# A gated cross-attention and mixture-of-experts block: gathers set among the sends, shared products split, two jobs of the start reordered

## The edit

In PRE the transposes of the rows' second half (h 2 and h 3) come ahead of the second values (v 1). The load of Wkv is issued by SyncE, ahead of x, and no longer by ScalarE behind the context. The up product of `shared_up(0)` comes after the last tile's projection and the logits of tiles 4 and 5, and that of `shared_up(3)` after `positions(1)`. GpSimd issues nine gathers before the first send, where it issued eight, and no gather is left for after the sends: gather 15 goes out between sends 6 and 7.

```diff
--- before.py
+++ after.py
@@ -272,8 +272,7 @@
         NIDENT, NEPS = 2, 3
         NCONST = 25
         NSENT = 9
-        AHEAD = 8
-        HELD = 2
+        AHEAD = 9
         COH_STEP = 2
         PARTS = [(0, 2), (2, 4), (4, 6), (6, NC)]
 
@@ -281,11 +280,11 @@
         PRE = [(("ctx",), "act", 1), (("wkv",), "dve", 0), (("k", 0, 0), "act", 2), (("k", 0, 1), "act", 3),
                (("k", 1, 0), "dve", 4), (("k", 1, 1), "dve", 5), (("wq",), "act", 6), (("h", 0), "dve", 1),
                (("h", 1), "dve", 4), (("v", 0, 0), "act", 7), (("v", 0, 1), "act", 0), (("q", 0, 0), "dve", 5),
-               (("q", 0, 1), "dve", 6), (("wout",), "dve", 7), (("gate",), "act", 4), (("v", 1, 0), "dve", 2),
-               (("v", 1, 1), "act", 3), (("h", 2), "act", 4), (("h", 3), "act", 5), (("q", 1, 0), "dve", 4),
+               (("q", 0, 1), "dve", 6), (("wout",), "dve", 7), (("gate",), "act", 4), (("h", 2), "act", 4),
+               (("h", 3), "act", 5), (("v", 1, 0), "dve", 2), (("v", 1, 1), "act", 3), (("q", 1, 0), "dve", 4),
                (("q", 1, 1), "dve", 5)]
         JOBS = [job for job, _, _ in PRE]
-        LATE = JOBS.index(("v", 1, 0))
+        LATE = JOBS.index(("h", 2))
         LAST = len(PRE) - 1
 
         def wait_pre(eng, n):
@@ -346,6 +345,7 @@
 
         @block.sync
         def _(sp):
+            sp.dma_start(wkv_sb[:, :, 0, :], wkv.rearrange("(c p) l -> p c l", p=P)).then_inc(wkv_in, 16)
             x_v = x.rearrange("(t two) s c -> (two s) t c", two=2)
             for half in range(2):
                 t0, t1 = half * NT // 2, (half + 1) * NT // 2
@@ -509,10 +509,8 @@
                 gather(i)
             for i in range(NSENT):
                 send(i)
-                if AHEAD + i < NPAIR - HELD:
+                if AHEAD + i < NPAIR:
                     gather(AHEAD + i)
-            for i in range(NPAIR - HELD, NPAIR):
-                gather(i)
 
 
         @block.tensor
@@ -828,25 +826,26 @@
                 if first:
                     transpose_h2(0, 3)
                     logits(0, 0, MAXR)
-            shared_up(0)
+            shared_up(0, (0,))
             transpose_attn(NT - 1)
             out_projection(NT - 1)
             positions(0)
             transpose_h2(1, 0)
             transpose_h2(1, 1)
             logits(1, 0, 2)
-            shared_up(1, (0,))
+            shared_up(0, (1,))
             transpose_h2(1, 2)
             transpose_h2(1, 3)
             logits(1, 2, MAXR)
-            shared_up(1, (1,))
+            shared_up(1)
             shared_up(2)
             entries(0)
             base_counts()
             clear_acc(0)
             clear_acc(1)
-            shared_up(3)
+            shared_up(3, (0,))
             positions(1)
+            shared_up(3, (1,))
             for t in range(3):
                 shared_down(t)
             entries(1)
@@ -926,7 +925,6 @@
             ctx_v = ctx.rearrange("(t two) s c -> two s t c", two=2)
             for two in range(2):
                 act.dma_start(ctx_sb[two * BP:(two + 1) * BP, :, :], ctx_v[two, 0:BP]).then_inc(ctx_in, 16)
-            act.dma_start(wkv_sb[:, :, 0, :], wkv.rearrange("(c p) l -> p c l", p=P)).then_inc(wkv_in, 16)
             act.dma_start(g_sb[:, 0:1], g_xattn.partition_broadcast(P)).then_inc(g_in, 16)
             act.dma_start(g_sb[:, 1:2], g_ffn.partition_broadcast(P)).then_inc(g_in, 16)
             act.dma_start(wq_sb, wq.rearrange("(c p) n -> p c n", p=P)).then_inc(wq_in, 16)
@@ -971,7 +969,7 @@
             guess_rstd(1, NT // 2, NT, 2)
             copy_mine(JOBS.index(("wq",)), JOBS.index(("v", 0, 1)))
             normalise_half(1)
-            copy_mine(JOBS.index(("gate",)), JOBS.index(("h", 3)))
+            copy_mine(JOBS.index(("gate",)), JOBS.index(("v", 1, 1)))
 
             def normalise_x1(n):
```

## What the kernel has to compute

```python
x = x + tanh(g_xattn) * xattn(layernorm(x), ctx, Wq, Wkv_expand, Wout)   # 16 heads of 16, causal
x = x + tanh(g_ffn) * ffn(layernorm(x), ...)

# ffn, per token row:
scores = sigmoid(x @ gate_w.T)                     # 32 experts in 4 groups
# the 2 best groups by (scores + bias), then the 4 best experts in them; weights scores / sum * 2
pos = (cumsum(oh, axis=0) * oh).sum(-1) - 1        # slot of the token with its expert, 64 slots each
h = silu(buf @ w1) * (buf @ w3)                    # per expert, 256 -> 128
ob = h @ w2                                        # 128 -> 256
out = sum over the 4 choices of weight * ob[expert, slot]
shared = (silu(x @ shared_gate) * (x @ shared_up)) @ shared_down
return out + shared
```

## Baseline

| | |
|---|---|
| measured | 161.62 us, median of 3 (161.01 to 165.26) |
| profiled execution | 161.84 us, span 160.1 us |
| TensorE busy | 137.9 us, 86% |
| VectorE busy | 102.0 us, 64% |
| ScalarE busy | 66.1 us, 41% |
| GpSimd busy | 57.3 us, 36% |
| granted TensorE clock, mean | 0.989 |
| first gather issued | 98.51 us |
| first expert pair on TensorE | 101.95 us |

### One profiled run, no edit

How to read it: one execution, slowest core, us unless ns; L and a number is a source line. 1 busy time by engine, 2 the same in 40 slices (tenths; PEclk the granted TensorE clock), 3 DMA queues, 4 the chain that set the end, 5 groups by cost and what they waited for, 6 DMA issues and landing times.

```text
span 160.1 us, 3528 instructions
## 1 busy us (share of the span) xinstructions
PE 137.9 (86%) x1267; PEld 92.3 (58%) x1267; DVE 102.0 (64%) x345; ACT 66.1 (41%) x147; POOL 57.3 (36%) x86
## 2 busy tenths in 40 slices
PE   6769996999999888888889888789999997689880
PEld 6766563566776566665555466544444455466670
DVE  0059958767888988995899996133221352199971
ACT  0336859284555593623572212134444441121200
POOL 7872904422444000025000153774777772000000
PEclk9978999999999999999999999999999999999999
DMA  4999999999999999800475000442332318980006
GB/s 102 178 254 386 385 333 303 311 304 296 304 302 313 304 314 327 293 10 6 115 194 158 0 4 0 101 101 72 89 100 72 91 67 260 376 353 0 0 0 229
DMA packets 36150, 29.64 MB, mean 185 GB/s; under 512 B 4534, under 2 KB 34522, under 8 KB 36134
## 3 DMA queue, kind: packets, MB, share of 16 engines
q1 hardware_dynamic: 32136, 25.37, 53.6%
q0 software_dynamic: 1200, 3.00, 7.2%
q10 hardware_dynamic: 2798, 1.06, 3.4%
HBM read 22.14 MB, written 7.63 MB: 186 GB/s over the span
## 4 chain that ended last, share of the span: by engine, by line
PE 32%; DVE 28%; issue 13%; DMA 11%; ACT 6%; POOL 6%; POOLq 1%; ACTq 0%; DVEq 0%
PE bank L521 26%; PE bank L524 7%; DMA slot_room<-token_rows,token 7%; DMA attn_room<-in_ctx 5%; POOL parts L500 3%; POOL slot_room L488 3%; DVE w_sb L1468 3%; ACT pT_room L935 2%; DVE onehot L1442 2%; DVE w_sb L1469 2%; DVE kroom L1346 2%; DVE best L1288 1%; DVE ob_lo L1460 1%; DVE rowmax L1223 1%; DVE score L1282 1%
## 5 line engine op out<-in xcount | busy, mean ns | idle before, releaser
L462 POOL TENSOR_TENSOR kroom<-kT,rowmask 128x448 f32<-128x448 f32 x16 | 14.6, 932 | 18.2 <-PE bank L521 15.5
L488 POOL DMA_INDIRECT slot_room<-token_rows,token x16 | 16.8, 1048 | 8.7 <-issue 4.6
L521 PE MATMUL bank<-w_sb,kroom 128*64 128x256 f32 x128 | 17.4, 391 | 1.3 <-ACT kroom L935 1.0
L1447 DVE TENSOR_TENSOR ctxT_room<-ctxT_room,bank 128x128 f32<-128x128 f32 x16 | 4.6, 287 | 18.2 <-ACT ctxT_room L1103 18.1
L521 PE MATMUL bank<-ob_hi,onehot 128*128 128x256 f32 x49 | 12.7, 296 | 0.3 <-DVE onehot L1442 0.3
L521 PE MATMUL bank<-hT,kT 128*128 128x448 f32 x32 | 12.9, 546 | 0.0
L935 ACT ACTIVATE pT_room<-bank 128x512 f32<-128x512 f32 x16 | 8.7, 593 | 9.8 <-PE bank L524 9.7
L1223 DVE TENSOR_REDUCE rowmax<-bank 128x8 f32<-128x448 f32 x16 | 9.4, 619 | 4.2 <-PE bank L521 4.2
L521 PE MATMUL bank<-ob_lo,onehot 128*128 128x256 f32 x49 | 12.0, 282 | 0.0
L483 POOL TENSOR_TENSOR kroom<-eoh,entry_split 128x256 bf16<-128x256 bf16 x8 | 5.2, 674 | 18.3 <-DVE eoh L1312 15.4
L521 PEld LDWEIGHTS bank<-w_sb,kroom 128*64 128x64 f32 x128 | 8.0, 136 | 6.2 <-issue 3.2
(11 more groups left out here) (160 smaller groups left out, 283.4 us busy)
## 6 DMA issues: line engine op xcount, KB each, us to landing
w_sb<-in_L_ffn_w SPq DMA_DIRECT2D x32, 256.0 KB, 5.4
w_sb<-in_L_ffn_w SPq DMA_DIRECT2D x8, 512.0 KB, 6.4
parts<-rows SPq DMA_DIRECT2D x1, 3584.0 KB, 16.2
w_sb<-parts SPq DMA_DIRECT2D x3, 1024.0 KB, 8.6
x_dram<-x_sb SPq DMA_DIRECT2D x4, 224.0 KB
token_rows<-rows SPq DMA_DIRECT2D x4, 224.0 KB
probs_room<-x_dram SPq DMA_DIRECT2D x1, 896.0 KB, 6.8
x_sb<-in_x SPq DMA_DIRECT2D x2, 256.0 KB
```

Source lines behind the costliest of these rows:

```text
L462: pool.tensor_tensor(sbv(kblk[:, t % 2, c, :], "p (b h k) -> p b h k", b=2, h=HPR), src.unsqueeze(2).to_broadcast([P, 2, HPR, S]), rowmask ...
L488: pool.indirect_dma_start(out=gathered[:, i, :], out_offset=None, in_=token_rows, in_offset=bass.IndirectOffsetOnAxis(ap=token[:, i:i + 1] ...
L521: return nc.tensor.matmul(out_, lhsT, rhs, start=start, stop=stop, **kw)
L1447: nc.vector.tensor_tensor(hid[:, i % 2, :], hid[:, i % 2, :], bank[UP_BANK][:, F:2 * F], ALU.mult).then_inc(hid_ready, 1)
```

## Measured

Change in run time: -3.7%.

The changed kernel takes 155.43 us, median of 4 (154.76 to 155.82). Its ratio to the kernel before is 0.963, with a 95% interval of 0.957 to 0.970: faster, by about 6.0 us. The profiled execution took 154.76 us, span 153.0 us; TensorE is busy 135.6 us of it (89%, before 86%), VectorE 102.2 us, and the mean granted clock (as a share of full speed) is 0.997. Some executions of these kernels run at a lower granted clock and take longer (the kernel before, on one chip: 163.97 us at 0.975, beside 161.44 us at 1.00); medians here leave them out, and where a profile is of such an execution the text gives its time and clock.

What follows compares the result with a forecast made beforehand. It took TensorE, busy 86% of the span, as held directly or through its feeding engine at three places. 161.6 - 1.1 - 1.6 - 3.0 = 155.9 us, put at 156.4 for losses between engines, range 154.7 to 159.3.

Steps and rivals of the forecast that it cites:

- The direction: Whole kernel: faster by over 2% at chance 0.84, within 2% at 0.12, slower by over 2% at 0.04.
- the three places of the gain: Start, middle and end of the kernel, where TensorE or its feeding engine is held: gains 1.1, 1.6 and 3.0 us.
- the start: Transposes first, so ScalarE copies hT while TensorE does the values; second projection begins about 1.1 us sooner, and that lasts.
- the end: Last gather, issued between sends at about 128, lands before it is needed: gain 3.0 us, not the wait's 6.5.
- the middle: Last tile's attention transpose: one half product of 1.77 us moved behind it starts VectorE's routing chain sooner, gain 1.6 us.
- the load of Wkv: Start: on the other queue it makes x about 0.7 us later, within VectorE's slack; counted as 0.
- the next thing in line: End: last send and loads one GpSimd slot, 1.3 us, later; first part needs 5.4 us, lands at 138.5.
- the slack for x: Start: VectorE has more slack than x's delay of about 0.7 us before TensorE needs it.
- losses between engines: Whole kernel: some of the summed gain will be lost between engines, so 156.4 us instead of 155.9.
- The slower case: Start contention with Wkv delays all by 2 us, first part takes 9.7 us, costing 1.3 more; routing VectorE-bound: 163.5 us.

## Looking back

### Why the prediction was right, and where its terms were off

The prediction was 156.4 us, range 154.7 to 159.3; measured were 155.43 us, 6.0 us faster than before. The direction, the three places of the gain and the sizes of the start and the end held. In the middle it took a wrong bound, so that term was twice too large, and it put the load of Wkv at nothing.

**The main cause: the last gather no longer runs beside the loads of the parts.** In the kernel before it was issued at 132.07 us, 0.3 us after SyncE had begun to issue the loads of 3.5 MB of sent results, and took 7.40 us; the median gather takes 3.1. VectorE idled 6.52 us for it, and TensorE 0.92 and 1.14 us for the last two gathers. In the kernel after, it is issued at 124.31 us, and neither engine waits for a row of it. With the last two gathers held back behind the sends again, and eight ahead in place of nine, and all else as in the kernel after, the kernel took 158.76 us (by ratio some 3.0 us more than the kernel after), and the stage of the expert pairs took 2.84 us longer; the profiles of the kernels before and after differ there by 3.48 us. The prediction had 3.0 us.

**Why that gather was slow.** With the loads of the kernel before made to wait for it, and nothing else changed, it landed about 3.3 us after its issue (132.03 to 135.3 us), and the kernel took 160.21 us, 1.1 us less than before, although its loads began 3.5 us later. So it was the traffic beside it, not its place in GpSimd's queue as such: the DMA engines were busy 93% of the time from 132 to 138 us in the kernel before, and 43% with the loads held back. This agrees with the Trainium skill, page "DMA: Bandwidth & Descriptors", section "Issuing engines are not separate DMA queues": transfers started by different engines run on the same 16 DMA engines and interleave there.

**Why 3 us and not the 6.5 us of the wait.** The prediction said that the next thing in line, the first part of the sent results, would take up the rest, as the last send goes out one GpSimd slot, 1.3 us, later. That step was right. Counted from the first gather, the loads start 34.58 us later where it was 33.27, so 1.3 us later as forecast. After the change they start at 129.53 us, the addition at 134.43, 4.90 us behind (forecast 5.4), and VectorE idles 0.97 us for it. Measured from the first gather, the addition starts 39.48 us later (134.43 - 94.95) where it was 42.96 us (141.47 - 98.51): 3.48 us, the whole difference of the stage.

**The start: right mechanism, nearly the right size.** In the kernel before, TensorE stood idle for 1.42 us before the second query projection until ScalarE, busy for 1.2 us with values, had copied the normalised rows. The prediction counted 1.1 us; the time from the first scores to that projection fell by 1.32 us (4.77 to 3.45), and came back (4.78) when only the order of these jobs was taken back; that kernel took 157.38 us, by ratio 2.2 us more than the kernel after, give or take 1.2. Until the attention transpose of tile 6 none of it was lost.

**Wkv: counted as nothing, worth about 0.9 us.** The prediction weighed only x's later landing against VectorE's slack. It did not see that Wkv itself was late: issued at 2.51 us behind the context, it could be used at 9.71 us in the kernel before, and in the two other profiles with that order TensorE idled 1.09 and 1.90 us until ScalarE had doubled it. Nor did the slack for x hold: VectorE first used x at 7.57 to 7.90 us in the three profiles with the old order and at 7.99 to 9.80 us in the five with the new one, and in all five the chain begins with x, where it began with the context or with Wkv (up to 8.04 us from issue). The load moved alone, in the kernel before, made it 0.9 us faster, between 0.3 and 1.6 (ratio 0.994, 0.990 to 0.998). The profiles of the kernels before and after show 1.42 us at the first scores, but about 0.9 us of that, an estimate from single executions, is a lower clock and not the load: in that execution of the kernel before, the first 18 transposes took 3.79 us at a granted clock that was 0.50 from 10 to 13 us, and a kernel that could use Wkv as late (9.77 us) but kept a clock of 1.00 began the first scores 0.93 us sooner. How the loads share this first stretch was not settled.

**The middle: the step that failed.** The prediction gave 1.6 us to the half product of 1.77 us moved from ahead of the last tile's attention transpose, because the chain of waits ran through it. It brought 0.78 us: from tile 6's attention transpose to tile 7's it took 4.59 us in place of 5.37, and 5.36 us when only the shared products were made whole again (155.92 us). In the kernel before, VectorE finished that tile's attention at 73.03 us (72.61 and 0.42) and TensorE reached it at 73.95:

```profile
72.61 0.42 DVE L1247 TENSOR_TENSOR attn_room<-bank,rowrec 128x256 f32<-128x256 f32 x1
```

```profile
73.95 0.38 PE L524 MATMUL bank<-ident,attn_room 128*128 128x128 f32 x2
```

Take TensorE's work away, and VectorE holds the step, which the profile after shows as 0.56 us of idle TensorE. VectorE had finished only 0.92 us before TensorE came, and that was the bound of the gain; it could be read in the timeline of the kernel before. What was gained there went on to the first gather nearly whole (24.63 us from that transpose, 24.56 before).

Over all, 3.0 (by times) + 1.3 and 0.8 (by traces) + 0.9 us (by times) makes 6.0 us, the measured difference. That it fits to a tenth is partly chance: by times alone the start's order came to 2.2 us, the four parts to 6.9 us, and each of these times is uncertain by about 1 us. That the forecast sum of 155.9 us came out so close is partly luck too, since the 0.8 us too many in the middle and the 0.9 us too few for Wkv cancelled; and the 0.5 us set aside for losses between engines was not lost. The slower case that the prediction named, 163.5 us, adds up to 163.8 by its own terms (161.6 - 1.1 + 2 + 1.3); it did not come about, as the first part took 4.9 us to its use and not 9.7.

### What to carry to other kernels

A piece of work on the chain is worth no more than the slack of whatever would hold the same step next: look up when the other operand is ready (here that left 0.8 us, not 1.8) and when the next transfer lands (here 3 us, not 6.5). A small gather that the engines wait for is put ahead of a bulk load, or the load behind it. Small changes at the start of a kernel are judged by repeated times, not by one pair of profiles: compare the granted clock of the stretch first.

### What was not expected of the hardware

A gather of 128 rows, issued 0.3 us after the loads of 3.5 MB, took 7.4 us; in two other kernels that also issued it beside these loads the slowest took 7.0 and 7.8 us; with the loads waiting for it no gather took over 3.8 us. Holding back 3.5 MB for 3.5 us cost nothing: that kernel ended 1.1 us sooner. In one execution of the kernel before with only the load of Wkv moved, TensorE idled 2.63 us for a late gather, its granted clock was 0.50 from 135 to 141 us, and the stage of the pairs took 1.97 us longer, so a late small transfer can cost more than its wait. The first four matrix transposes of the context took 0.80 us in all in the kernel before, after 2.18 us in which TensorE was idle, and the granted clock in the stretch from 8 to 12 us was 0.71, part of it at 2.4 GHz and part, from 10 to 12 us, at 1.2 (0.50); in the kernel after, with 0.82 us of idle time, they took 0.66 us at 1.00, but a third kernel kept 1.00 in that stretch after an idle time of 2.35 us, so the gap's length does not by itself explain it.
